# Macaron block on eight cores: where the Gram entries of the delta-rule scan are made, and how its 8x8 blocks are solved

## What was changed

Every head's Gram entries are made in the projections: after each head, TensorE multiplies that head's keys with themselves and with its queries in chunks of 128 tokens, VectorE masks out the 8x8 blocks and sums them into a small table, and the two tables (`gk_d`, `gq_d`) go to memory. The scan reads them back broadcast over all 128 partitions, 1.8 MB a super-block for keys and 2 MB for queries. The products of `keys` and `queries`, `gram`, `copy_G` and VectorE's `k_pairs` are gone. GpSimd (`solve_rows`) multiplies Gram entries and decays and forms the inverses of the two 4x4 triangles of each block; VectorE then solves a block in three products and three sums over the last axis (`mult`, `total`) and one addition (`lower`) for each group. The decay table has one buffer instead of two, with what later readers need in small copies (`D0`, `DE`). The order of GpSimd's list changes, and the matmuls that compute nothing go from 11 to 26 in a super-block with queries.

```diff
 # projections, TensorE
+            def gram(h):
+                pe.wait_ge(kc_done, h + 1)
+                pe.wait_ge(silu_done, conv_no(M * h + MATS.index("q")) + 1)
+                after(pe, gram_cut, 2 * h)
+                kqh = kq[h // HC % 2][:, :, h % HC, :]
+                for f in range(FT):
+                    own = kc[h % 2][:, f * P:(f + 1) * P]
+                    if f < FT - QT:
+                        last = pe.matmul(tp[0][:, f * P:(f + 1) * P], own, own, start=True, stop=True)
+                    else:
+                        both = kqh.rearrange("p (i c) t -> p i c t", c=QSUP)[:, 1:3, 4 * (f - QT):4 * (f - QT) + 4, :]
+                        bank = tp[0][:, QT * P:] if f == FT - QT else tp[1][:, 0:QT * P]
+                        last = pe.matmul(bank, own, both, start=True, stop=True)
+                last.then_inc(gram_mm, 1)
...
+                if h and m == "v":
+                    gram(h - 1)
+            gram(H - 1)
 # projections, ScalarE
+                if m == "a":
...
+                    act.activation(kc[h % 2][:, :].rearrange("p (c t) -> p c t", t=SUP), res_of(h, "k"), ACT.Copy).then_inc(kc_done, 1)
 # projections, VectorE
+            def cut(h):
...
+                dve.tensor_tensor(gm[:, 0:FT, :], tp[0][:, :].rearrange("p (f t) -> p f t", t=P), mid(own, 1, FT), ALU.mult).then_inc(gram_cut, 1)
+                dve.tensor_tensor(gm[:, FT:, :], tp[1][:, 0:QT * P].rearrange("p (f t) -> p f t", t=P), mid(own, 1, QT), ALU.mult).then_inc(gram_cut, 1)
+            def blocks_of(h):
+                dve.wait_ge(gram_cut, 2 * h + 2)
+                for out, chunks in ((gk[:, 0:FT - QT + 1, h, :], gm[:, 0:FT - QT + 1, :]), (gk[:, FT - 1:, h, :], gm[:, FT:FT + 1, :]),
+                                    (gq[:, :, h, :], gm[:, FT - 1::QT, :])):
+                    ins = dve.tensor_reduce(out, chunks.rearrange("p f (b t) -> p f t b", t=BLK), mybir.AxisListType.X, ALU.add)
...
 # scan, SyncE
+            def load_grams(c):
+                after(sp, f_done, c)
+                after(sp, n_step, 12 * (c - 1) + 6)
+                for j in range(NB):
+                    src = gk_d[c:c + 1, j, 1:].rearrange("c t n s -> c t (n s)").broadcast_to([P, BLK - 1, N * BLK])
+                    sp.dma_start(Gr[:, :, j, :, :].rearrange("p t n s -> p t (n s)"), src).then_inc(g_in, 16)
...
+            def load_queries(c):
+                u = c % 2
+                after(sp, o_step, BLK * nq(c - 1))
+                sp.dma_start(Gq[u][:, :, :, :, :], gq_d[c - QSUP:c - QSUP + 1].broadcast_to([P, NB, BLK, N, BLK])).then_inc(gq_in[u], 16)
...
                     sp.dma_start(Ab[:, :, :], al_d[c:c + 1].broadcast_to([P, N, D])).then_inc(al_ld, 16)
+                if c < LAST:
+                    load_grams(c + 1)
+                    load_values(c + 1)
+                    if is_q(c + 1):
+                        load_queries(c + 1)
 # scan, GpSimd
+            def solve_rows(c):
+                u = c % 2
+                pool.wait_ge(g_in, 16 * NB * (c + 1))
+                pool.wait_ge(dp_step, DP * (c + 1))
...
+                for h in range(2):
+                    kn = KN[u][:, h, :, :, :, :].rearrange("p j n t s -> p (j n) t s")
+                    for t in range(1, HB):
+                        at = HB * h + t
+                        pool.tensor_tensor(kn[:, :, t, 0:t], gram[:, at - 1, :, HB * h:at], dec[:, :, HB * h:at, at], ALU.mult).then_inc(n_step, 1)
+                pool.tensor_tensor(KF[u][:, :, :, :, :].rearrange("p j n t s -> p (j n) t s"),
+                                   gram[:, HB - 1:, :, 0:HB].rearrange("p t n s -> p n t s"),
+                                   dec[:, :, 0:HB, HB:BLK].rearrange("p n s t -> p n t s"), ALU.mult).then_inc(f_done, 1)
...
+                pool.tensor_tensor(pq[:, :, 0:2], f[:, :, 9:15:5], f[:, :, 4:10:5], ALU.mult).then_inc(n_step, 1)
 # (five more small products and sums)
             decays(0)
+            solve_rows(0)
...
             for c in range(NSUP):
                 if c and is_q(c - 1):
-                    q_pairs(c - 1)
                     o_mult(c - 1)
                 if c < LAST:
                     decays(c + 1)
+                    solve_rows(c + 1)
                 if c < LAST - 1:
                     state_decay(c, 0)
+                    state_decay(c, 1)
                 if c < LAST and is_q(c + 1):
-                    queries(c + 1)
-                if c < LAST - 1:
-                    state_decay(c, 1)
+                    q_pairs(c + 1)
                 if c + 2 < NSUP:
                     keys(pool, c + 2)
 # scan, TensorE: gram(m) gone from the list
-        FILLS, FILLQ = (4, 4, 4, 4, 4, 4, 2, 8), (2, 1, 0, 0, 0, 0, 2, 6)
+        FILLS, FILLQ = (4, 4, 4, 4, 4, 4, 2, 8), (3, 3, 3, 3, 3, 3, 2, 6)
 # scan, VectorE
-            def k_pairs(c, s):
...
+            def mult(c, g, j, i):
...
+                f = KF[u][:, j, HEADS[g]] if i == 1 else KN[u][:, i // 2, j, HEADS[g]]
+                x = solved(g, c, j)[:, :, HB * (i // 2):HB * (i // 2) + HB]
...
+                dve.tensor_tensor(tmp[g][:, :, :, :], f, mid(x, 2, HB), ALU.mult).then_inc(chain[g], 1)
+            def total(c, g, j, i):
...
+                dve.tensor_reduce(dst, tmp[g][:, :, :, :], mybir.AxisListType.X, ALU.add).then_inc(chain[g], 1)
+            def lower(c, g, j):
...
+                dve.tensor_tensor(x, red[g][:, :, :], x, ALU.add).then_inc(chain[g], 1)
                     begin(c, 0, j)
-                    for s in range(LEAD):
-                        mult(c, 0, j, s)
...
+                    mult(c, 0, j, 0)
                     if j < NB - 1:
                         carry(c, 0, j)
+                    total(c, 0, j, 0)
+                    mult(c, 0, j, 1)
                     begin(c, 1, j)
+                    total(c, 0, j, 1)
+                    mult(c, 1, j, 0)
+                    lower(c, 0, j)
+                    total(c, 1, j, 0)
+                    mult(c, 0, j, 2)
+                    mult(c, 1, j, 1)
+                    total(c, 0, j, 2)
+                    total(c, 1, j, 1)
                     finish(c, 0, j)
+                    lower(c, 1, j)
...
```

More of the change, by code:

```diff
@@ L401, with projections @@
 BACK = K // 2 * 2
-def projections(nc, xt, ident, w, w_in, x1, live, k_d, v_d, a_d, q_d, g_d, b_d, W, cw_d, ba, Wb, bb):
+def projections(nc, xt, ident, w, w_in, x1, live, k_d, v_d, a_d, q_d, g_d, b_d, gk_d, gq_d, W, cw_d, ba, Wb, bb):
     with ExitStack() as ctx:
@@ L424, in projections @@
         sup = {m: QSUP if m in "qg" else NSUP for m in MATS}
-        res = {m: [s_.sb(f"{m}{j}", [P, sup[m], HC, SUP]) for j in range(2)] for m in MATS}
+        kq = [s_.sb(f"kq{j}", [P, NSUP + QSUP, HC, SUP]) for j in range(2)]
+        res = {m: [s_.sb(f"{m}{j}", [P, sup[m], HC, SUP]) for j in range(2)] for m in "vag"}
+        res["k"], res["q"] = [t[:, 0:NSUP] for t in kq], [t[:, NSUP:] for t in kq]
+        FT, QT, BT = T // P, TL // P, P // BLK
+        same = s_.sb("same", [P, BT, BLK])
+        gm = s_.sb("gm", [P, FT + QT, P])
+        gk, gq = s_.sb("gk", [P, FT, N, BLK]), s_.sb("gq", [P, QT, N, BLK])
+        nbT = s_.sb("nbT", [P, FT, N])
+        kc = [s_.sb(f"kc{j}", [P, T]) for j in range(2)]
         dst = dict(zip("kvqag", (k_d, v_d, q_d, a_d, g_d)))
@@ L442, in projections @@
         gate_done, silu_done, sig_done = (s_.sem(n) for n in ("gate_done", "silu_done", "sig_done"))
+        same_done, nbT_mm, nbT_done, kc_done, gram_mm, gram_cut, gram_done, g_scaled, g_out = (
+            s_.sem(n) for n in ("same_done", "nbT_mm", "nbT_done", "kc_done", "gram_mm", "gram_cut", "gram_done", "g_scaled", "g_out"))
         UNITS = [(h, m) for h in range(H) for m in MATS]
@@ L499, in _ @@
             pool.tensor_tensor(rstd[:, :], ve[:, :], half[:, :], ALU.pow).then_inc(rstd_done, 1)
+            pool.memset(same[:, :, :], 1.0).then_inc(same_done, 1)
+            pool.wait_ge(same_done, 1)
+            pool.affine_select(out=same[:, :, :], in_=same[:, :, :], compare_op=ALU.is_ge, fill=0.0, base=0,
+                               pattern=[[-BLK, BT], [0, BLK]], channel_multiplier=1).then_inc(same_done, 1)
+            pool.wait_ge(same_done, 2)
+            pool.affine_select(out=same[:, :, :], in_=same[:, :, :], compare_op=ALU.is_ge, fill=0.0, base=BLK - 1,
+                               pattern=[[BLK, BT], [0, BLK]], channel_multiplier=-1).then_inc(same_done, 1)
             for n, (h, m) in enumerate(UNITS):
@@ L537, in _ @@
                 last.then_inc(proj_done, 1)
+                if n == 0:
+                    pe.wait_ge(b_done, 2)
+                    for f in range(FT):
+                        last = pe.transpose(tp[1][:, f * N:(f + 1) * N], be[:, 1, f * P:(f + 1) * P], ident[0:H, 0:H])
+                    last.then_inc(nbT_mm, 1)
+                if n == M:
+                    pe.wait_ge(nbT_done, 1)
+                if h and m == "v":
+                    gram(h - 1)
+            gram(H - 1)
         @block.scalar
```

(123 more changed lines are left out.)

158 lines of the change are left out of this document (80 added, 78 removed).

## The program it belongs to

```python
q, k, v = (silu(causal_depthwise_conv(x @ W.T, w, b)) for q, k, v)   # 16 heads of 128, k also * 128**-0.5
a    = sigmoid(x @ Wa.T + ba)          # a decay for every head and row of the state
beta = sigmoid(x @ Wb.T + bb)
def step(S, inp):                      # S: 128 x 128 for each head
    q_t, k_t, v_t, a_t, b_t = inp
    err = einsum('ndq,nq->nd', S, k_t) - v_t
    S = S * a_t[:, :, None] - (b_t[:, None] * err)[:, :, None] * k_t[:, None, :]
    return S, einsum('ndq,nq->nd', S, q_t)
_, o = lax.scan(step, S0, xs)          # 512 tokens, one after the other
```

## Baseline

| what | value |
|---|---|
| time, three runs | 1361.25, 1362.38, 1370.83 us |
| profiled execution: its own time; span of the slowest core | 1353.81 us; 1351.9 us |
| spans of the cores | 1333.8 to 1351.9 us, granted clock 0.863 to 0.884 |
| busy: PE, DVE, ACT, POOL | 82%, 74%, 49%, 42% |
| projections | until about 435 us, their stores until about 460 us |
| scan | from there to about 1200 us |
| a super-block without queries | 40 us (five state decays, two to a super-block, in 600 to 700 us) |
| a super-block with queries | 50 us (four of each of its operations in 920 to 1120 us) |

### Its profile

How to read it: one execution, slowest core, us unless ns; L and a number is a source line. 1 busy time by engine, 2 the same in 40 slices (tenths; PEclk the granted TensorE clock), 3 DMA queues, 4 the chain that set the end, 5 groups by cost and what they waited for, 6 DMA issues and landing times. The chain is left out here.

```text
span 1351.8 us, 17081 instructions; the slowest of 8 cores (1333.8 to 1351.9 us)
## 1 busy us (share of the span) xinstructions
PE 1105.0 (82%) x4491; PEld 673.5 (50%) x4491; DVE 999.6 (74%) x3220; ACT 667.9 (49%) x1730; POOL 574.1 (42%) x667
## 2 busy tenths in 40 slices
PE   1767766599999368999999998888889888657998
PEld 1323322278888325555555555545545545414575
DVE  5999989667777369888888878687986878873310
ACT  7999898356666244554444543453452444311110
POOL 0000000245555175335564455398597588833000
PEclk9777777699999778988889988797996899857999
DMA  3522211038668512211112211102102101007600
GB/s 85 164 71 81 89 63 39 29 106 228 196 200 209 162 41 71 71 71 40 63 40 71 79 68 43 48 32 79 47 32 79 47 33 47 1 1 244 211 0 16
DMA packets 57007, 111.46 MB, mean 82 GB/s; under 512 B 4576, under 2 KB 37696, under 8 KB 52560
## 3 DMA queue, kind: packets, MB, share of 16 engines
q1 hardware_dynamic: 54896, 92.02, 21.5%
q10 hardware_dynamic: 2016, 18.35, 4.1%
HBM read 83.83 MB, written 26.53 MB: 82 GB/s over the span
## 5 line engine op out<-in xcount | busy, mean ns | idle before, releaser
L1161 ACT ACTIVATE sc_X<-sc_pX,sc_mask 64x16 f32<-64x16 f32 (+4 forms) x768 | 138.7, 274 | 88.7 <-PE sc_pC L1042 85.9
L1270 DVE TENSOR_TENSOR sc_pC<-sc_tmp,sc_pC 128x56 f32<-128x56 f32 (+6 forms) x896 | 162.7, 193 | 13.4
L1263 DVE TENSOR_TENSOR sc_tmp<-sc_G,sc_pC 128x56 f32<-128x56 f32 (+6 forms) x896 | 157.3, 185 | 12.6
L933 POOL TENSOR_TENSOR sc_S<-sc_S,sc_Ab 128x1024 f32<-128x1024 f32 x28 | 65.7, 2348 | 194.7 <-issue 173.5
L306 ACT ACTIVATE f_lev<-f_m,f_half_of,f_less 128x1024 uint16<-128x1024 int32 (+2 forms) x102 | 137.3, 1455 | 13.5 <-PE f_po L266 6.9
L257 PE MATMUL f_pgu<-f_xnT,f_lev 128*128 128x512 f32 (+1 forms) x176 | 105.9, 769 | 44.5 <-DVE f_lev L363 44.5
L505 POOL TENSOR_TENSOR pr_wl<-ab_w,pr_wh 128x512 fp32r<-128x512 f32 x80 | 103.1, 1301 | 85.1 <-ACT pr_wh L551 85.1
L1082 PE MATMUL sc_pW<-sc_busy 128*128 128x512 bf16 x378 | 117.9, 441 | 20.5 <-DVE sc_S L1333 20.5
L628 DVE SCALAR_TENSOR_TENSOR pr_y<-pr_pp,pr_cw,pr_y 128x511 f32<-128x511 f32 (+1 forms) x144 | 94.8, 660 | 50.8 <-ACT pr_y L578 47.4
L886 POOL TENSOR_TENSOR sc_Dp<-sc_Dp,sc_a 128x64 f32<-128x64 f32 (+7 forms) x128 | 105.9, 827 | 15.2 <-DMA sc_b<-b_d 6.4
L1246 DVE TENSOR_TENSOR sc_pC<-sc_zt,sc_pC 128x128 f32<-128x128 f32 (+5 forms) x126 | 51.4, 408 | 81.9 <-PE sc_pC L1042 64.8
(11 more groups left out here) (181 smaller groups left out, 2440.6 us busy)
## 6 DMA issues: line engine op xcount, KB each, us to landing
ab_w<-in_W ACTq DMA_DIRECT2D x14, 1280.0 KB, 6.5
sc_Ab<-al_d SPq DMA_DIRECT2D x14, 1024.0 KB, 4.5
sc_b<-b_d SPq DMA_DIRECT2D x16, 512.0 KB, 5.4
f_idx<-in_idx SPq DMA_DIRECT2D x15, 512.0 KB, 4.4
ou_gu<-gu_d SPq DMA_DIRECT2D x1, 5504.0 KB, 40.8
gu_d<-f_lev SPq DMA_DIRECT2D x10, 512.0 KB, 2.9
k_d<-pr_k SPq DMA_DIRECT2D x4, 1024.0 KB, 5.7
v_d<-pr_v SPq DMA_DIRECT2D x4, 1024.0 KB, 8.9
```

The costliest lines, as they stand in the source:

```text
L1161: ins = act.activation(dst[..., n, :], src[..., n, :], ACT.Copy, scale=mask_[:, n:n + 1])
L1263: dve.tensor_tensor(tmp[g][:, :, 0:m], f, solved(g, c, j)[:, :, s:s + 1].broadcast_to([P, HG, m]), ALU.mult).then_inc(chain[g], 1)
L1270: dve.tensor_tensor(rb, tmp[g][:, :, 0:m], rb, ALU.add).then_inc(chain[g], 1)
```

## Expected

VectorE was taken to carry the scan's chain; relieving it was to gain 88 us over the super-blocks. Less 20 us for Gram matmuls and 15 for stalls and first loads, net -53 us: 1310 us, range 1262 to 1362.

## Measured

New time over old: 1.059, so slower.

The changed kernel takes 1445.77 us, median of four runs (1440.24 to 1458.01), against 1364.6 us for the kernel before: 1.059 times as long (95% interval 1.054 to 1.065). The profiled execution took 1458.01 us, its slowest core 1456.1 us.

What follows compares the result with a forecast made beforehand.

Steps and rivals of the forecast that it cites:

- VectorE loses 10 us a super-block: Scan: VectorE sheds the keys' decay products, 5.1 us, and a shorter solve saves 5 us, about 10 us a super-block.
- Super-blocks at 36 us without queries and 43 with them: Scan: super-blocks fall from 40 us to 36 without queries and from 50 to 43 with them, 88 us gained.
- The ring: Scan: loads, GpSimd's factors, then state decays in one ring hold super-blocks at 40 and 51 us; kernel 1400 us; slower 0.11.
- The projections: Projections: Gram matmuls add 20 us over 16 heads; stalls, last head's tables and the scan's first loads add 15 more.

## Review

### Why the prediction was wrong

The prediction was 1310 us, 53 us faster; the change made the kernel 81 us slower. The main cause is where the new loads stand in SyncE's list. The changed kernel issues a super-block's Gram tables and values behind the store of the decay row (the super-block's decays, which TensorE turns at the start of the super-block's solving so that they can be loaded back for all partitions). GpSimd's factors for the solve wait for the loads; the state decays, GpSimd's products of the state with those decays, stand behind the factors in its list; TensorE's state updates wait for the state decays, and most of them stand ahead of the next decay row. This is a ring, and each super-block without queries is one turn of it: 52.5 us on the slowest core, where the kernel before took 40.3. With the tables and values issued earlier, and nothing else changed, the kernel took 1291 to 1319 us in five of six runs (1391 in the sixth), against 1432 to 1458 for the changed kernel. (The two were not run side by side; the kernel before reached 1366 us next to the one and 1363 next to the other.)

- **VectorE loses 10 us a super-block: right.** The solve came out at six instructions of 280 to 290 ns and one of 189, as estimated (300 and 190). In a super-block without queries VectorE's busy time went from 35.2 to about 22 us.

- **Super-blocks at 36 us without queries and 43 with them: the step that failed.** The prediction took each engine's work as the length of a super-block. It saw that GpSimd would wait for loads that themselves wait for earlier work, and put that into a few us without following the wait around. As lengths of an open list the two figures were near: with the loads early, super-blocks took 34.2 to 41.3 us without queries and 42.0 to 46.7 with them on the eight cores, and the kernel 1312 us, about the predicted 1310; the closeness is in part luck, since the forecast's price for the projections was some 14 us too high. But work of 25 us on GpSimd and some 31 on TensorE is no bound where they wait for each other in a circle: what counts is the sum along the circle. One turn of 49.4 us in the trace is made up so: from the state decay at 651.4 over the updates and the decay row to the store at 675.5, 24 us; until the loads are there at 689.4, 14 us; until the factors are done at 700.8 and the next state decay starts, 11 us.

- **The ring was named, with 1400 us, as the way to the other side, and given 0.11.** It is what happened. Its 40 us for super-blocks without queries were still 9 to 12 too few. Part of that is TensorE's clock, which was not in it: the next point.

- **TensorE's clock: not in the prediction at all.** In 500 to 900 us TensorE stood idle six times for the state decays, 5.0 to 10.8 us each, and the first state update behind each wait ran at half clock (1.2 GHz); in five of the six the matmuls just ahead of the wait had run at full clock (2.4 GHz). Four state-update matmuls that take 0.71 us at full clock took 1.22 us:

```profile
569.28 0.71 PE L1172 MATMUL sc_pZ<-sc_wF,sc_kS 32*128 32x128 f32 x4
...
655.01 1.22 PE L1172 MATMUL sc_pZ<-sc_wF,sc_kS 32*128 32x128 f32 x4
```

Over these 400 us the granted clock was 0.90 before and 0.68 after. The row before:

```profile
500.00:900.00 400.00, 363.55 (x1688) 215.21 (x1686) 338.34 (x1563) 185.32 (x789) 210.97 (x242) 0.90 0.19 59
```

Filling that wait with 20 matmuls that compute nothing, the loads as late as ever, raised the clock to 0.79 and took the kernel from 1438 us to 1370 to 1383. So of the some 120 to 145 us that the early loads give back, about 60 come from filling the wait. The rest is not split further: it holds the wait itself and what the early loads add to the clock beyond 0.79 (0.93 in 500 to 860 us on the fastest core).

The Trainium skill's page "TensorE: Matmul & The Clock Gate", section "HAM oscillation — how this bites in real kernels", tells of a loop whose wait for a load lets the clock drop on every tile, so that each starts at half rate. The trace agrees in those five turns: 10.75 us idle in one of them, then 1.22 us instead of 0.71. It also shows that idle time is not the whole of it. In the sixth turn the clock had already fallen at about 582 us, with TensorE busy 13.8 of the 14 us around it. And with the loads early three cores of eight ran one whole super-block at half clock, 57.3 us instead of 33.4, while TensorE was busy for 55 to 56 of them. What lowered the clock there no run isolates.

- **Volume was not it, once the loads are early.** With early loads, and 27.5 MB of Gram tables left out, the kernel took 1313.05 us, as with them. With late loads the 14 us until they land are a part of every turn, and whether smaller tables would have shortened it was not tried; nor was whether the 2 MB of query tables a super-block cost something.

- **The projections: 35 us forecast, about 21 paid.** For the Gram matmuls 20 us were worked out, and the projections' matmuls took 20.7 us longer from first to last. (The Gram matmuls were busy 16.5 + 9.8 us over 16 heads, 1.6 us a head; the forecast's 1.3 was already more than its own row gives, 1.1 us for the 768 columns of a head.) The further 15 us for stalls and first loads did not show: the first value product follows the last projection matmul by 34.9 us, 33.9 before.

- **GpSimd's order alone was not the cure.** With the state decays moved ahead of the factors, and the loads left late, the kernel took 1422.85 us: the factors came late, and VectorE stood 130 us for them.

Two things stay open. With early loads the cores took 1251 to 1314 us in one execution, and no run isolates how much of that is the clock that each was granted; the one super-block at half clock is 24 us of it on three of them. And the change also put 15 more matmuls that compute nothing into each super-block with queries; no run took them out.

### What to carry to other kernels

When a change takes work out of the busiest engine and adds loads and waits, do not add up busy times: write down for one turn of the loop who waits for whom, and look for a circle that passes through the place where the new load stands in its issuer's list. A load whose source has long been in memory should be issued ahead of any wait for this turn's results, not behind it. Count a wait of TensorE twice, once as the wait and once as the slower matmuls that may follow it, and read the granted clock of the stretch.

### What the runs showed of the hardware that was not expected

With the loads early, the same list of a super-block took 33.4 us at a granted clock of 1.00 and 57.3 us at 0.50, with TensorE busy for 56.0 us of the latter: half clock does not need an idle TensorE. With GpSimd's state decays moved ahead and the loads late, the same list of 167 matmuls took 42.6 or 53.3 us in turn on one core, the clock 0.74 or 0.63, VectorE's and GpSimd's busy time being equal within 3%. And adding 280 matmuls that compute nothing made a kernel about 60 us faster (1438 to 1370-1383 us), because they stood in a wait of TensorE. A sum over the last axis on VectorE (128x128 to 128x32) took 290 ns, close to the product of the same size (280 ns).
